# A transposed operand made in another way: DMA transposes of two float16 parts instead of TensorE transposes out of PSUM, in an 8-core decoder block kernel

**Profiler page.** How to read it: one execution, slowest core, us unless ns; L and a number is a source line. 1 busy time by engine, 2 the same in 40 slices (tenths; PEclk the granted TensorE clock), 3 DMA queues, 4 the chain that set the end, 5 groups by cost and what they waited for, 6 DMA issues and landing times.

```text
span 61.0 us, 1351 instructions; the slowest of 8 cores (60.2 to 61.0 us)
## 1 busy us (share of the span) xinstructions
PE 55.5 (91%) x442; PEld 43.0 (71%) x442; DVE 46.3 (76%) x126; ACT 43.1 (71%) x98; POOL 37.3 (61%) x80
## 2 busy tenths in 40 slices
PE   1999899999999999999999999999999999989700
PEld 0333589788976798989659987746669899968300
DVE  1054089998989997968969699895888887999910
ACT  2604548928899899599698959999653589997300
POOL 5204022007689996591699928768988898786600
PEclk9999999999999999999999999999999999999995
DMA  0664679788200000000000000000000000001591
GB/s 0 213 144 106 226 191 220 151 259 248 92 0 11 0 0 0 0 5 0 16 0 5 0 0 0 0 0 0 0 11 0 0 0 0 0 0 51 231 351 55
DMA packets 2614, 3.94 MB, mean 65 GB/s; under 512 B 432, under 2 KB 1072, under 8 KB 2608
## 3 DMA queue, kind: packets, MB, share of 16 engines
q1 hardware_dynamic: 2464, 3.87, 21.7%
q10 hardware_dynamic: 144, 0.00, 0.1%
HBM read 2.82 MB, written 1.05 MB: 63 GB/s over the span
## 4 chain that ended last, share of the span: by engine, by line
PE 65%; DMA 14%; ACT 10%; DVE 3%; issue 2%; SPq 1%
PE bank L950 45%; DMA wq_sb<-in_wq 8%; DMA wvT_sb<-in_wvT 5%; PE bank L1079 4%; PE bank L1100 3%; PE bank L1129 3%; PE bank L1137 3%; ACT L555 2%; ACT qT L574 2%; PE bank L1115 2%; ACT xn L545 2%; PE bank L1004 1%; PE bank L1125 1%; ACT tern_n L487 1%; DVE amax L844 1%
## 5 line engine op out<-in xcount | busy, mean ns | idle before, releaser
L669 DVE BATCH_NORM_STATS2 st<-x 128x6 f32<-128x512 f32 x10 | 7.0, 698 | 4.1 <-DMA x<-in_x 4.0
L370 POOL TENSOR_TENSOR rstd<-var,mhalf 128x2 f32<-128x2 f32 (+1 forms) x10 | 6.5, 651 | 0.8
L340 POOL TENSOR_TENSOR rstd<-var,mhalf 128x2 f32<-128x2 f32 x4 | 2.8, 712 | 6.2 <-DVE var L681 6.1
L397 POOL TENSOR_TENSOR sums<-x 128x256 f32<-128x256 f32 (+1 forms) x10 | 6.0, 620 | 0.4 <-DVE x L827 0.2
L956 PE MATMUL bank<-warm 128*128 128x512 bf16 x12 | 4.6, 568 | 1.2 <-DVE warm L673 1.2
L950 PE MATMUL bank<-v_hi,pT_hi 128*128 128x256 f16 x20 | 5.5, 274 | 0.0
L950 PE MATMUL bank<-v_lo,pT_hi 128*128 128x256 f16 x20 | 5.5, 273 | 0.0
L950 PE MATMUL bank<-v_hi,pT_lo 128*128 128x256 f16 x20 | 5.4, 272 | 0.0
L389 POOL TENSOR_TENSOR xv<-x,late_sb 128x512 f32<-128x512 f32 x4 | 5.4, 1377 | 0.0
L531 ACT ACTIVATE prob<-bank,ebias,exp_scale 128x128 f32<-128x128 f32 (+3 forms) x8 | 4.9, 613 | 0.1
L950 PE MATMUL bank<-xT_hi,q_hi 128*128 128x128 f16 (+3 forms) x16 | 4.7, 299 | 0.0
(11 more groups left out here) (137 smaller groups left out, 170.3 us busy)
## 6 DMA issues: line engine op xcount, KB each, us to landing
x<-in_x SPq DMA_DIRECT2D x4, 256.0 KB, 4.4
out_y<-yout SPq DMA_DIRECT2D x3, 256.0 KB, 2.3
wk_sb<-in_wk SPq DMA_DIRECT2D x1, 256.0 KB, 3.4
wq_sb<-in_wq SPq DMA_DIRECT2D x2, 128.0 KB, 5.0
wvT_sb<-in_wvT SPq DMA_DIRECT2D x1, 256.0 KB, 3.3
wfT_sb<-in_wffnT SPq DMA_DIRECT2D x1, 256.0 KB, 6.2
late_sb<-in_late SPq DMA_DIRECT2D x1, 256.0 KB, 6.9
ctx_sb<-in_ctx_kv SPq DMA_DIRECT2D x2, 128.0 KB, 6.2
```

Source lines behind the costliest of these rows:

```text
L370: link(nc.gpsimd.tensor_tensor(rstd[k][u][:], var[k][u][:], mhalf[:, 0:n], ALU.pow))
L397: nc.gpsimd.tensor_tensor(sums[b][:, span(u), j, :], x3[b][:, span(u), 0:P], x3[b][:, span(u), P:2 * P], op).then_inc(sums_ready[u], 1)
L669: return nc.vector.bn_stats(dst.rearrange("p i s -> p (i s)"), src[:, first:first + 2, :].rearrange("p i c -> p c i"))
```

**Timings so far.**

| | before |
|---|---|
| time, median of 2 runs (range) | 63.0 us (62.8 to 63.2) |
| profiled execution: its time, its span | 62.96 us, 61.0 us |
| span of the 8 cores | 60.2 to 61.0 us |
| granted TensorE clock, mean by core | 0.986 to 1.0 |
| TensorE matmul busy | 55.5 us, 91% of the span |
| VectorE busy | 46.3 us, 76% |
| ScalarE busy | 43.1 us, 71% |
| GpSimd busy | 37.3 us, 61% |

**Reference program.**

```python
def _layernorm(x, axis=-1, eps=1e-05):
    m = jnp.mean(x, axis=axis, keepdims=True)
    v = jnp.var(x, axis=axis, keepdims=True)
    return (x - m) / jnp.sqrt(v + eps)
...
    def _L0_attn_ref(x, Wq, bq, Wk, bk, Wv, bv):   # causal attention, one head, C = 256
        q = x @ Wq.T + bq
        k = x @ Wk.T + bk
        v = x @ Wv.T + bv
        att = jnp.einsum('btc,bsc->bts', q, k) * scale
        att = jnp.where(causal, att, jnp.finfo(att.dtype).min)
        att = jax.nn.softmax(att, axis=-1)
        out = jnp.einsum('bts,bsc->btc', att, v)
...
    x = x + _L0_attn_ref(_layernorm(x, axis=-1), L0_attn_Wq, L0_attn_bq, L0_attn_Wk, L0_attn_bk, L0_attn_Wv, L0_attn_bv)
    x = x + _L0_xattn_ref(_layernorm(x, axis=-1), ctx_1024, ctx_1024, ctx_1024)   # gated by a context of 64 rows
    x = x + _L0_ffn_ref(_layernorm(x, axis=-1), L0_ffn_weight)   # Hadamard, 4-bit rounding, ternary weight
```

**Modification.** For batch 1 alone the float32 tiles are no longer transposed by TensorE. ScalarE writes the high part by rows (`scaled_hi`: `xs_hi`, float16, one half at a time), GpSimd writes the low part by rows (`input_lo` on GpSimd: `xs_lo = xn0 - xs_hi`), and SyncE issues DMAs with transpose=True for each 128x128 tile of both, 16 in all, in the order high half 0, low half 0, high half 1, low half 1. The factor XN_UP goes into the reciprocal deviation of batch 1. The waits of `query` and `value` of batch 1 count these DMAs. VectorE's and ScalarE's steps that took batch 1's parts out of PSUM are gone, one warming matmul fewer is run, and the lists of the five engines stand in a new order; among others VectorE computes the statistics of batch 1's first half (`input_stats(1, 0)`) ahead of `input_lo(0, 1)` and of the scales of the value weights.

```diff
@@ sync @@
+            def transposed_rows(h, part, ready, out, done):
+                sp.wait_ge(ready, h + 1)
+                for i in (2 * h, 2 * h + 1):
+                    for kc in range(KC):
+                        sp.dma_start(out[:, kc, i * P:(i + 1) * P], part[:, i, kc * P:(kc + 1) * P], transpose=True)\
+                            .then_inc(done, 16)
+
+            for h in range(NH):
+                transposed_rows(h, xs_hi, xs_hi_ready, xT_hi[1], xT_hi_ready[1][h])
+                transposed_rows(h, xs_lo, xs_lo_ready, xT_lo[1], xT_ready[1][h])
@@ gpsimd @@
-                    link(nc.gpsimd.tensor_scalar(var0[b][:, tiles], st0[b][:, tiles, 2], C * LN_EPS, None, ALU.add))
+                    link(nc.gpsimd.tensor_scalar(var0[b][:, tiles], st0[b][:, tiles, 2], C * LN_EPS, XN_UP ** -2,
+                                                 ALU.add, ALU.mult))
+            def input_lo(h):
+                tiles = slice(h * NH, (h + 1) * NH)
+                pool.wait_ge(xs_hi_ready, h + 1)
+                nc.gpsimd.tensor_tensor(xs_lo[:, tiles], xn0[1][:, tiles], xs_hi[:, tiles], ALU.subtract)\
+                    .then_inc(xs_lo_ready, 1)
...
             input_rstd(1, 0, (0, 1))
+            input_rstd(1, 1, (2, 3))
+            input_lo(0)
             weights_abs_sum()
-            input_rstd(1, 1, (2, 3))
             input_with_bias(0, 0)
+            input_lo(1)
             input_with_bias(0, 1)
...
@@ scalar @@
+            def scaled_hi(h):
+                tiles = slice(h * NH, (h + 1) * NH)
+                for i in (2 * h, 2 * h + 1):
+                    act.wait_ge(xn0_ready[1][i], 1)
+                nc.scalar.activation(xs_hi[:, tiles], xn0[1][:, tiles], ACT.Copy).then_inc(xs_hi_ready, 1)
...
             query_hi(0, 0)
+            normalise_input(1, 1)
+            normalise_input(1, 0)
             query_hi(0, 1)
+            scaled_hi(0)
             value_hi(0, 0)
             weights_abs()
             value_hi(0, 1)
-            normalise_input(1, 0)
-            normalise_input(1, 1)
+            normalise_input(1, 3)
+            normalise_input(1, 2)
             exp_bias(0, 0)
+            scaled_hi(1)
             exps(0, 0)
-            normalise_input(1, 2)
-            input_hi(1, 0)
-            normalise_input(1, 3)
...
@@ vector @@
+            input_stats(1, 0)
+            input_lo(0, 1)
+            wv_scales()
             query_scales()
-            wv_scales()
-            input_lo(0, 1)
             value_weights_lo()
-            input_stats(1, 0)
+            input_stats(1, 1)
...
-            input_lo(1, 0)
...
-            input_lo(1, 1)
...
@@ tensor @@
             def query(b, h):
...
-                pe.wait_ge(xT_hi_ready[b][h], 1)
+                pe.wait_ge(xT_hi_ready[b][h], 16 * NH * KC if b == 1 else 1)
...
             scores(0, 2)
             ternary_sums()
-            input_transposes(1, 0)
-            input_transposes(1, 1)
             scores(0, 3)
             query(1, 0)
             prob_transposes(0, 0)
-            input_transposes(1, 2)
-            input_transposes(1, 3)
+            prob_transposes(0, 1)
             value(1, 0)
-            prob_transposes(0, 1)
+            attend(0, 0)
+            prob_transposes(0, 2)
             query(1, 1)
             query_by_low_weights(1, 0)
-            attend(0, 0)
             query_by_low_weights(1, 1)
-            prob_transposes(0, 2)
             query_of_low_input(1, 0)
             query_of_low_input(1, 1)
             value(1, 1)
```

More of the change, by code:

```diff
@@ L170, in build @@
         rstd0 = per_batch("rstd0", [P, NT], F32)
+        xs_hi = sb("xs_hi", [P, NT, C], F16)
+        xs_lo = sb("xs_lo", [P, NT, C], F16)
         xT_hi = per_batch("xT_hi", [P, KC, T], F16)
@@ L232, in build @@
         xn0_ready = [[sem(f"xn0_ready_{b}_{i}") for i in range(NT)] for b in range(B)]
-        xT_psum = sem("xT_psum")
+        xT_psum, xs_hi_ready, xs_lo_ready = sem("xT_psum"), sem("xs_hi_ready"), sem("xs_lo_ready")
         xT_ready = [[sem(f"xT_ready_{b}_{h}") for h in range(NH)] for b in range(B)]
@@ L417, in _ @@
             input_rstd(1, 0, (0, 1))
+            input_rstd(1, 1, (2, 3))
+            input_lo(0)
             weights_abs_sum()
-            input_rstd(1, 1, (2, 3))
             input_with_bias(0, 0)
+            input_lo(1)
             input_with_bias(0, 1)
             input_with_bias(1, 0)
-            input_with_bias(1, 1)
[L424 to L428, removed]
+            ternary_weights()
+            ternary_levels()
+            unit_rstd(1, 0)
+            value_lo(0)
+            value_lo(1)
+            input_with_bias(1, 1)
             unit_rstd(1, 1)
@@ L440, in _ @@
             unit_rstd(2, 1)
+            output_step(1)
             unit_rstd(2, 2)
-            output_step(1)
+            unit_rstd(2, 3)
+            unit_rstd(2, 4)
             output_step(2)
-            unit_rstd(2, 3)
             output_step(3)
-            unit_rstd(2, 4)
             output_step(4)
@@ L591, in _ @@
             value_hi(0, 1)
-            normalise_input(1, 0)
-            normalise_input(1, 1)
+            normalise_input(1, 3)
+            normalise_input(1, 2)
             exp_bias(0, 0)
+            scaled_hi(1)
             exps(0, 0)
-            normalise_input(1, 2)
-            input_hi(1, 0)
-            normalise_input(1, 3)
             exps(0, 1)
+            exp_bias(0, 1)
             prob_hi(0, 0)
-            exp_bias(0, 1)
-            input_hi(1, 1)
             exps(0, 2)
+            prob_hi(0, 1)
+            value_hi(1, 0)
+            value_full(1, 0)
+            weight_levels()
             exps(0, 3)
-            prob_hi(0, 1)
-            value_full(1, 0)
-            value_hi(1, 0)
             query_hi(1, 0)
@@ L613, in _ @@
             prob_hi(0, 3)
-            weight_levels()
             exp_bias(1, 0)
             exps(1, 0)
+            normalise(0)
             exps(1, 1)
-            normalise(0)
             exp_bias(1, 1)
@@ L624, in _ @@
             prob_hi(1, 2)
+            normalised_taken(0)
             prob_hi(1, 3)
-            normalised_taken(0)
             gelu(0)
@@ L874, in _ @@
             value_lo(0, 0)
-            input_stats(1, 1)
             maximum(0, 0)
@@ L881, in _ @@
             ternary_step(0)
-            input_lo(1, 0)
             maximum(0, 3)
+            output_scale(0, 0)
+            prob_lo(0, 0)
+            ternary_step(1)
             weight_scale()
-            prob_lo(0, 0)
-            output_scale(0, 0)
-            input_lo(1, 1)
+            attended(0, 0)
             prob_lo(0, 1)
             output_scale(0, 1)
-            ternary_step(1)
-            attended(0, 0)
             query_lo(1, 0)
@@ L900, in _ @@
             maximum(1, 2)
+            maximum(1, 3)
             output_scale(1, 0)
-            maximum(1, 3)
             attended(0, 2)
@@ L929, in _ @@
             cross_attended(3)
+            cross_attended(4)
             crossed_stats(2)
-            cross_attended(4)
             quant_scale(1)
             quant_scale(2)
+            crossed_stats(3)
             quant_scale(3)
-            crossed_stats(3)
+            crossed_stats(4)
             quant_scale(4)
             output_rows(0)
-            crossed_stats(4)
             output_rows(1)
@@ L997, in input_transposes @@
                 pe.wait_ge(identity_ready, 1)
-                if b == 1:
-                    pe.wait_ge(q_bias_ready, 1)
-                    pe.wait_ge(m_ready, KC)
                 pe.wait_ge(xn0_ready[b][i], 1)
@@ L1012, in query @@
                 if b == 1:
+                    pe.wait_ge(m_ready, KC)
                     pe.wait_ge(wsb_ready, 1)
-                pe.wait_ge(xT_hi_ready[b][h], 1)
+                pe.wait_ge(xT_hi_ready[b][h], 16 * NH * KC if b == 1 else 1)
                 for kc in range(KC):
@@ L1031, in query_of_low_input @@
                 cols = slice(h * H, (h + 1) * H)
-                pe.wait_ge(xT_ready[b][h], 1)
+                pe.wait_ge(xT_ready[b][h], 16 * NH * KC if b == 1 else 1)
                 for mc in range(KC):
@@ L1038, in value @@
             def value(b, j):
-                pe.wait_ge(xT_ready[b][j], 1)
+                if b == 1:
+                    pe.wait_ge(q_bias_ready, 1)
+                    pe.wait_ge(m_ready, KC)
+                    pe.wait_ge(xT_hi_ready[b][j], 16 * NH * KC)
+                pe.wait_ge(xT_ready[b][j], 16 * NH * KC if b == 1 else 1)
                 pe.wait_ge(wv_hi_ready, 1)
@@ L1182, in _ @@
             keep_warm()
-            keep_warm()
             input_transposes(0, 0)
@@ L1186, in _ @@
             combined_weights(0, 0)
+            combined_weights(1, 0)
+            weights_sums()
             combined_weights(0, 1)
-            weights_sums()
-            combined_weights(1, 0)
             combined_weights(1, 1)
@@ L1235, in _ @@
             prob_transposes(1, 2)
+            normalised_transposes(0)
```

(3 more changed lines are left out.)

**Outcome.** The kernel now needs 23.3% more time.

| | before | after |
|---|---|---|
| time, median (range) | 63.13 us (62.75 to 64.27, 10 runs) | 78.43 us (77.31 to 82.99, 11 runs) |
| ratio to before, 95% interval | | 1.233 (1.226 to 1.240) |
| profiled execution: its time, span of its slowest core | 62.96, 61.0 us | 79.03, 77.3 us |
| span of the 8 cores | 60.2 to 61.0 us | 73.6 to 77.3 us |
| granted TensorE clock, mean by core | 0.986 to 1.0 | 0.890 to 0.954 |

What follows compares the result with a forecast made beforehand. TensorE was taken to set the pace from 24.5 to 36 us, so late operands from 16 chained transposing DMAs are lost time: 63.0 + 4.3 = 67.3, less 0.3 for freed VectorE time, 67.0 us; range 63.3 to 75.

Steps and rivals of the forecast that it cites:

- the price of a transposing issue: On SyncE, each of batch 1's 16 chained transposing DMAs was estimated to take 0.65 us to issue, against 0.43 us for an ordinary one.
- the sum of the prediction: Batch 1's last low tile ready near 29.2 us, 4.3 us late for TensorE: 63.0 + 4.3, less 0.3, gives 67.0 us.
- The extreme branch of the prediction: SyncE's transposing DMAs at 1.2 us each: the last tile comes near 38 us and the time is about 75 us.
- at 0.43 us an issue: SyncE's transposing DMAs issue as ordinary ones: the loss shrinks to about 1.3 us, for 64.3 us.
- The second step: First high half written near 16.8 us; VectorE's earlier statistics reading costs up to 0.9 us, paid back by removed transposes.
- the 0.9 us of transposes and 1.4 us of VectorE time: Work removed from TensorE and VectorE; counted in full if the DMAs stay hidden, for 61.6 us; chance of faster 0.11.
- The 0.3 us that the sum took off for freed VectorE time: Gain from VectorE work removed, taking the forecast from 67.3 to 67.0 us.

**Why the prediction was wrong.**

The direction was right, and so was the main mechanism, a chain of late operands that TensorE waits for; its size was not: 67.0 us was forecast with a range to 75, and 78.4 us was measured.

**The main cause.** SyncE issues the 16 DMAs with transpose one after another, and each issue holds it for 1.20 us, with about 0.04 us between them: from 17.6 to 38.6 us of the span. TensorE needs these tiles to go on with batch 1, stands for them four times (1.75, 4.22, 1.99 and 1.21 us), and reaches the low-input products of the second half at 39.8 us instead of 25.3. With the transpose flag taken off the same DMAs, and nothing else changed, the kernel took 68.1 us instead of 78.4: 10.3 of the 15.3 us hang on the transposing form. For the other 5 us the runs give a rough split only. Where TensorE transposes and the lists stand in the new order the kernel took 66.97 us (65.41 at its fastest); with the steps around batch 1's early statistics put back it took 64.04 us, about 1 us above the kernel before; the rest is what a chain of 16 plain copies still costs. The transfers are not the limit, since a tile lands 2.3 us after its issue starts (1.9 us for a plain copy), and with a quarter of the rows the DMA engines' busy share fell from 0.15 to 0.04 while an issue took as long.

**The step that failed: the price of a transposing issue.** It was put at 0.65 us, from the 0.43 us of an ordinary load and a guess on top. The guess was that two-byte scattering makes it somewhat dearer; it was 1.20 us. On the slowest core the last tile landed at 39.75 us instead of the forecast 29.2, and 16 x (1.24 - 0.65) = 9.4 of these 10.5 us are this price. With the measured 1.24 us from one issue to the next the sum of the prediction gives 16.8 (the forecast start of the chain) + 19.8 + about 1.1 (2.3 us to land, less the last issue itself) = 37.7 us for the last landing, and about 75.5 us in all. The 2 us that are still missing to 39.75 are a start 0.8 us later and one issue that took 1.2 us longer than the others. The extreme branch of the prediction, 1.2 us an issue and 75 us, was thus nearly the true one, and it was put at the edge of the range with no room for anything else. With DMAs that move 32 rows instead of 128 an issue still took 1.23 us: the price does not go with the rows moved, so a scaling from bytes could not have found it. Why the transposing form holds the engine longer is open. The small slips of the sum don't matter beside this: the last low tile was wanted at 25.3 us and not at 24.9, and at 0.43 us an issue the same sum gives 0.8 us of lateness and 63.5 us, not 1.3 and 64.3.

**The second step: the start of the chain and the early read.** The first issue was to start at 16.8 us and the early read of batch 1's statistics was to cost at most 0.9 us and to be paid back. The new lists alone, with TensorE's transposes kept, took 65.4 to 67.0 us, so 2.4 to 4 us more than before: VectorE stood up to 2.24 us for batch 1's rows, with batch 0's low part behind it. With VectorE's reading of these statistics, and the steps of ScalarE and GpSimd that use them, put back to their old places the kernel took 64.0 us. The delay was not paid back in the wait either, because it moves the chain itself: over the cores the first transposing issue follows the start of batch 0's value products by 2.8 to 2.9 us. In the changed kernel the first transposing issue starts between 15.7 and 18.7 us, depending on the core, and the time is that of the slowest core. Besides, on every core one issue in the 16 took 0.4 to 1.2 us longer than the others; the slowest core had one of 2.37 us.

**The granted clock.** It was not in the sum. It fell to 0.50 (1.2 GHz) while TensorE stood in its wait of 4.22 us, and on the slowest core it stayed there until about 44 us, 4 us past the end of the last wait. Work that runs at half speed between two waits for a DMA only shortens the next wait. Behind the last wait it cost 1.5 to 2.2 us on three of the eight cores, the three with the longest spans, and nothing on the other five. Filling the waits with idle matmuls held the clock at 1.00 and brought no gain (79.6 us); in its profiled execution a chain of issues 0.8 us longer on the mean and longer stores at the end covered what the clock gave back, so what the half clock costs the kernel's time is left open between nothing and about 2 us.

**What was right.** TensorE set the pace of the stretch before, its steps behind the late operand can't go round it, and the 0.9 us of transposes and 1.4 us of VectorE time that were freed are worth nothing while TensorE waits. The 0.3 us that the sum took off for freed VectorE time no run shows: from batch 1's scores to the end the cores took 32.5 to 33.1 us, and 32.7 to 33.1 us before.

The Trainium skill, page "Advanced Engine Details and Errata", section "X-Bar Transpose (TRN2)", says that transposing DMAs are as fast as regular ones. For tiles of 32 KB in a chain of separate instructions the runs show otherwise, 1.20 us against 0.59 us to issue, and the measurement decides.

**What to carry to other kernels.**

Before moving work to a chain of small DMAs, multiply the count by the issue time of that very form and compare the product with the slack of the consumer; the size of the tiles and the free bandwidth say nothing about it. Here 16 x 1.24 = 20 us stood against about 8 us, from the first source tile at 17.6 us to the use of the last transposed one at 25.3 us in the kernel before, to save 0.9 us of TensorE. Where no row has the form's price, let the range reach well past the dearest plausible price, and move a step that waits for a load only behind the steps that don't need it.

**What the runs showed of the hardware.**

- A DMA with transpose holds the issuing engine for 1.15 to 1.24 us, with 128 rows of a tile or with 32; a plain copy of the same tile, SBUF to SBUF, for 0.59 to 0.60 us; a plain load of 192 KB from HBM for 0.43 us.
- On every core one issue among the 16 was longer, up to 2.37 us. It is no matter of the transpose: of the plain copies one on every core took 0.89 to 2.16 us instead of 0.59. Why is open.
- The granted clock fell to 0.50 while TensorE stood idle; here it lengthened the path only behind the last wait, by up to 2.2 us on a core; with half the DMAs four cores kept 0.81 from 38 us to the end.
